# A decoder's first stage: channel halves added on VectorE before the layer norm's two sums

## What was changed

h of both halves is added on VectorE and the sum is split into a high and a low part; the mean is then two matmuls instead of four. In the same way the squares of both halves are added and then split, and the variance is two matmuls instead of four. ScalarE no longer writes the high part of the squares itself. The cast of h's second half now comes behind the sum, and the fc products wait for the low parts of h by themselves.

```diff
-        sq_parts, squares_parts = parts("sq", [P, 2, W]), parts("squares", [P, W])
+        sq_parts, squares_parts = parts("sq", [P, W]), parts("squares", [P, W])
+        sum_parts = parts("sum", [P, W])
...
             # tensor: mean(n)
                 for part in (1, 0):
-                    for m in range(2):
-                        pe.wait_ge((low_ready, high_ready)[part], 2 * n + m + 1)
-                        mm = pe.matmul(mean_ps[:], ones_r[:], hidden(n, m)[part], start=(part == 1 and m == 0), stop=(part == 0 and m == 1))
+                    pe.wait_ge((sum_low, sum_high)[part], n + 1)
+                    mm = pe.matmul(mean_ps[:], ones_r[:], sum_parts[part][:], start=(part == 1), stop=(part == 0))
             # tensor: variance(n)
                     pe.wait_ge((sq_low, sq_high)[part], n + 1)
-                    for m in range(2):
-                        mm = pe.matmul(var_ps[:], ones_r[:], sq_parts[part][:, m], start=(part == 1 and m == 0), stop=(part == 0 and m == 1))
+                    mm = pe.matmul(var_ps[:], ones_r[:], sq_parts[part][:], start=(part == 1), stop=(part == 0))
             # tensor: fc(n)
                 for m in range(2):
+                    pe.wait_ge(low_ready, 2 * n + m + 1)
             # scalar: body(n)
                 act.wait_ge(c_ready, n + 1)
-                act.activation(sq_parts[1][:], c[:], ACT.Square).then_inc(sq_high, 1)
                 act.activation(sq[:], c[:], ACT.Square).then_inc(sq_ready, 1)
             # vector: hidden(n, m)
+                if n:
+                    dve.wait_ge(low_ready, 2 * n - 1 + m)
                 dve.scalar_tensor_tensor(h[:, m], conv_ps[:, m], cols[:, m:m + 1], gate[:, m], ALU.add, ALU.mult).then_inc(h_ready, 1)
                 dve.wait_ge(h_ready, 2 * n + m + 1)
+                if m:
+                    if n == 0:
+                        dve.wait_ge(out_centred, 1)
+                    dve.tensor_tensor(sq[:, 1], h[:, 0], h[:, 1], ALU.add).then_inc(h_summed, 1)
+                    dve.wait_ge(h_summed, n + 1)
+                    dve.tensor_copy(sum_parts[1][:], sq[:, 1]).then_inc(sum_high, 1)
+                    dve.wait_ge(sum_high, n + 1)
+                    split_low(dve, sum_parts[0][:], sq[:, 1], sum_parts[1][:]).then_inc(sum_low, 1)
                 if n > 1:
                     dve.wait_ge(y_ready, n - 1)
                 dve.tensor_copy(h_parts[1][:, n % 2, m], h[:, m]).then_inc(high_ready, 1)
             # vector: body(n)
                 dve.wait_ge(sq_ready, n + 1)
-                split_low(dve, sq_parts[0][:], sq[:], sq_parts[1][:]).then_inc(sq_low, 1)
+                dve.tensor_tensor(sq[:, 0], sq[:, 0], sq[:, 1], ALU.add).then_inc(sq_summed, 1)
+                dve.wait_ge(sq_summed, n + 1)
+                dve.tensor_copy(sq_parts[1][:], sq[:, 0]).then_inc(sq_high, 1)
+                dve.wait_ge(sq_high, n + 1)
+                split_low(dve, sq_parts[0][:], sq[:, 0], sq_parts[1][:]).then_inc(sq_low, 1)
```

More of the change, by code:

```diff
@@ L232, in conv_mlp_stage @@
         fc_ready, scaled_ready, s_ready, y_ready = sem("fc_ready"), sem("scaled_ready"), sem("s_ready"), sem("y_ready")
+        sq_summed, h_summed, sum_high, sum_low = sem("sq_summed"), sem("h_summed"), sem("sum_high"), sem("sum_low")
         squares_ready, y_var_ready, y_log_ready, rstd_ready, normed = (
```

## What the kernel has to compute

```python
p = hidden_states @ in_proj_w.T
h, gate = (p[..., :I], p[..., I:])          # I = 256
conv = grouped_causal_conv(h, conv_w) + conv_b   # 4 taps, 8 groups
h = conv * silu(gate)
residual = h
hn = _layernorm(h, ln_g, ln_b)              # mean and variance over the 256 channels
m = silu(hn @ fc_w.T + fc_b) @ cproj_w.T + cproj_b
h = m + residual
return h @ out_w.T                          # followed by x + ..., and a layer norm over 128
```

## Where the time went without the edit

| | |
|---|---|
| time, median of 2 runs | 604.38 us (603.70 to 605.06) |
| the profiled execution's own time | 602.45 us |
| its span on the slowest core | 600.5 us |
| spans of the eight cores | 597.6 to 600.5 us |
| TensorE busy (matmul) | 553.4 us, 92% |
| VectorE, ScalarE, GpSimd busy | 378.2, 327.6, 222.2 us |

### Profiler output for the unedited kernel

How to read it: one execution, slowest core, us unless ns; L and a number is a source line. 1 busy time by engine, 2 the same in 40 slices (tenths; PEclk the granted TensorE clock), 3 DMA queues, 4 the chain that set the end, 5 groups by cost and what they waited for, 6 DMA issues and landing times. The chain is left out here.

```text
span 600.5 us, 11661 instructions; the slowest of 8 cores (597.6 to 600.5 us)
## 1 busy us (share of the span) xinstructions
PE 553.4 (92%) x4715; PEld 391.5 (65%) x4715; DVE 378.2 (63%) x704; ACT 327.6 (55%) x538; POOL 222.2 (37%) x219
## 2 busy tenths in 40 slices
PE   4999999988999999998999898898999997988997
PEld 2777777756677777776566553565578773645774
DVE  2555554669788878783488847899775523514554
ACT  3277777678677786774455337000044616755665
POOL 1436767816312333300055252032543000653553
PEclk9999999999999999999999999899999999899999
DMA  8920000002332222200000014000000000200000
GB/s 204 304 80 0 2 1 1 0 1 43 63 64 45 48 45 31 36 1 1 2 0 2 0 43 171 1 0 1 1 3 2 3 2 4 89 1 1 1 0 18
DMA packets 9732, 19.77 MB, mean 33 GB/s; under 512 B 4112, under 2 KB 5904, under 8 KB 8784
## 3 DMA queue, kind: packets, MB, share of 16 engines
q1 hardware_dynamic: 9680, 19.04, 12.8%
HBM read 15.11 MB, written 0.26 MB: 26 GB/s over the span
## 5 line engine op out<-in xcount | busy, mean ns | idle before, releaser
L727 POOL CAST s_Qbd<-s_Q 32x512 fp32r<-32x512 f32 x56 | 34.1, 608 | 71.0 <-ACT s_Q L685 68.0
L1130 DVE TENSOR_REDUCE s_top<-s_s_ps 128x16 f32<-128x1024 f32 x36 | 44.0, 1223 | 24.7 <-PE s_s_ps L900 16.2
L1055 ACT ACTIVATE s_E<-s_E 128x1024 f32<-128x1024 f32 x36 | 38.0, 1056 | 26.2 <-DVE s_E L1132 26.0
L934 PEld LDWEIGHTS s_o_ps<-s_Vbd,s_PT 128*64 128x64 f32 x1152 | 36.5, 138 | 17.9 <-ACT s_PT L1088 10.5
L1132 DVE TENSOR_TENSOR s_E<-s_s_ps,s_top 128x1024 f32<-128x1024 f32 x36 | 44.1, 1224 | 1.2
L934 PE MATMUL s_o_ps<-s_Vbd,s_PT 128*64 128x18 f32 x1152 | 40.1, 212 | 3.1 <-ACT s_PT L1088 3.1
L1374 POOL TENSOR_TENSOR s_h<-s_u,s_a 128x512 f32<-128x512 f32 x16 | 20.2, 1286 | 60.6 <-PE s_up_ps L1269 45.1
L2447 ACT ACTIVATE s_share<-s_E 128x128 f32<-128x128 f32 (+7 forms) x8 | 5.5, 693 | 66.5 <-DVE s_E L2575 66.5
L1088 ACT COPY s_PT<-s_t_ps 128x512 f32<-128x512 f32 x72 | 38.2, 582 | 6.2 <-PE s_t_ps L916 6.0
L900 PE MATMUL s_s_ps<-s_Kbd,s_Qbd 64*128 64x256 f32 x432 | 35.8, 297 | 6.0 <-DVE s_E L1132 4.5
L916 PE MATMUL s_t_ps<-ident,s_E 128*128 128x128 f32 x288 | 40.0, 283 | 0.0
(11 more groups left out here) (487 smaller groups left out, 1441.3 us busy)
## 6 DMA issues: line engine op xcount, KB each, us to landing
s_Kbd<-s_K SPq DMA_DIRECT2D x112, 32.0 KB
s_C<-in_ctxT SPq DMA_DIRECT2D x9, 256.0 KB, 3.1
others<-in_xT SPq DMA_DIRECT2D x1, 1792.0 KB, 13.6
s_raw_experts<-in_s_gate SPq DMA_DIRECT2D x1, 1280.0 KB, 8.6
s_raw_experts<-in_s_up SPq DMA_DIRECT2D x1, 1280.0 KB, 11.1
s_raw_experts<-in_s_down SPq DMA_DIRECT2D x1, 1280.0 KB, 7.5
s_w_down<-in_s_down SPq DMA_DIRECT2D x1, 1024.0 KB, 10.4
s_raw_experts<-in_s_gate SPq DMA_DIRECT2D x1, 1024.0 KB, 12.3
```

Of the source, the lines that this page charges most:

```text
L727: pool.tensor_copy(Qbd[rows, part, :, i % 2], Q[rows, part].bitcast(F32)).then_inc(placed, 1)
L934: mm = pe.matmul(o_ps[b * S:(b + 1) * S, hp * 2 * DV:(hp + 1) * 2 * DV], PT[:, tile * 4 + b * 2 + c, a * S:(a + 1) * S], Vbd[:, u, 2 * pr ...
L1055: act.activation(E[:, pr % 2], E[:, pr % 2], ACT.Exp, scale=DH ** -0.5).then_inc(exp_ready, 1)
L1130: dve.tensor_reduce(top[:, e], s, AX_X, ALU.max).then_inc(top_ready, 1)
```

## Timing with the edit

Run time went up by 1.9%.

The changed kernel takes 617.57 us (median of 11 runs, 612.2 to 620.94) against 604.52 us before (median of 10): the ratio is 1.0186, interval 1.0143 to 1.0229. The profiled execution took 614.07 us, with a span of 612.1 us on the slowest core (607.1 to 612.1 over the cores). It is slower, by about 11 us, where 5 us less was forecast.

What follows compares the result with a forecast made beforehand. The prediction took TensorE to bound the first stage. Per chunk it kept 0.46 us at the variance and 0.2 at the mean, times eight 5.3 us, giving 599.1 us, range 596.5 to 602.8.

Steps and rivals of the forecast that it cites:

- TensorE sets the pace, and a matmul of 512 columns is worth 0.23 us: First stage: TensorE busy all 14.00 us of the stretch; four matmuls take 0.92 us, 0.23 each.
- The variance chain takes 2.43 us against 2.42, so TensorE keeps its 0.46 us: First stage, variance: new add, cast and subtraction cost about what leaves, so TensorE keeps 0.46 us per chunk.
- The bound of 0.95 us: Variance chain on VectorE: the add and the subtraction of 512 columns were priced at most 0.95 us each.
- the saving named: Variance in the first stage: TensorE keeps 0.46 us per chunk from the matmuls that leave.
- The mean keeps about 0.2 of its 0.46 us, in every chunk: First stage, mean: TensorE waits 0 to 0.5 us for the low sum, keeping about 0.2 us in each of eight chunks.
- VectorE gets 2.5 to 3.5 us more work per chunk: First stage: VectorE's added work is 2.5 to 3.5 us per chunk, and it still fits.
- The cast of h behind the sums costs nothing, since its products come later: First stage: the cast of h moves behind the sums, but the products using it come half a chunk later.
- The way to a slower kernel that was named: First stage: VectorE, sharing buffers with GpSimd, takes 1.2 us per operation; TensorE waits over 1 us per chunk, at mean and variance; 608 us.
- Later stages don't change: Stages after the first: no change in time, so nothing added to the 5.3 us saving.

## Review

### Why the prediction was wrong: the new VectorE operations were priced as if they ran alone

The main cause of the outcome (ratio 1.0186, some 11 us slower) is that the change takes matmuls from TensorE and puts dependent VectorE operations in front of the ones that stay, and these operations are held up by GpSimd. With all operations kept and only GpSimd's put in another order, so that it stays clear of the squares, the ratio fell to 1.0053 and the first stage gave back 7.3 of the 9.5 us that it had lost (2.4 of the 7.3 at the start, where VectorE's casts and splits of two weights, no part of the change, ran free of GpSimd as well). Of the 9.5 us 3.9 are lost in the five middle chunks, 2.3 in the first and 2.9 at the last.

- *TensorE sets the pace, and a matmul of 512 columns is worth 0.23 us:* right. With the squares' operations kept clear of GpSimd, one chunk took 12.92 us, 0.8 us less than before; four matmuls are worth 0.92. (The weight load at 93.67 us, called the first mean matmul's, is the second's, the first being at 93.24; the matmuls after it start at 93.89, 94.12, 94.36 and 94.59, so the price holds.)
- *The variance chain takes 2.43 us against 2.42, so TensorE keeps its 0.46 us:* this step failed, and with it the sign. The add, the cast and the subtraction took 1.59, 0.72 and 1.65 us, 3.96 together, and TensorE waited 1.19 us for the last. The bound of 0.95 us was the mean of a group that held instructions from 0.69 to 1.73 us, some alone and some behind a GpSimd instruction; such a mean is no upper bound for an instruction put at another moment. The longest of the group, with the GpSimd instruction that it stood behind, and one beside which GpSimd ran nothing:

```profile
41.34 1.20 POOL L245 TENSOR_TENSOR s_x_low<-others,s_x_high 128x512 fp32r<-128x512 f32 x1
41.37 1.73 DVE L245 TENSOR_TENSOR s_squares_low<-s_squares,s_squares_high 128x512 fp32r<-128x512 f32 x1
...
123.87 0.69 DVE L245 TENSOR_TENSOR s_squares_low<-s_squares,s_squares_high 128x512 fp32r<-128x512 f32 x1
```

With GpSimd kept away by its order alone the three took 0.69, 0.43 and 0.69 us, and the wait went away in four of five chunks. With only the variance half of the change the kernel was slower by a ratio of 1.0040, and its slow chunks (14.6 us against 13.64) were the three in which GpSimd splits expert weights and the next x under the squares; the first, where it splits no expert weights, took 13.28 instead of 13.73, about the saving named.
- *The mean keeps about 0.2 of its 0.46 us, in every chunk:* in the middle chunks it was better, 0.35 us per chunk with the mean half alone. But the forecast multiplied one middle chunk by eight, and the first and the last chunk are different. With the mean half alone the start was 2.8 us longer and the last two chunks 3.8 us, more than the 1.8 us gained between them; that kernel had a ratio of 1.0083. In the first chunk nothing covers the new operations, the add first waits 0.59 us for matmuls that still read its buffer, and the operations also push the casts of two weights back; in the last two they stand directly before the mean and before the scaling that the residuals wait for.
- *The clock was not thought of.* The idle time in the first chunk (TensorE busy for 2.19 of 4 us) is followed by a fall to 1.2 GHz, which all eight cores show, two of eight before. Filling the idle time with spare matmuls kept the clock at 1.00 and gave back some 1.2 us of the start.
- *VectorE gets 2.5 to 3.5 us more work per chunk:* it got 30 us in all, 3.8 per chunk, since the new operations ran longer than priced.
- *The cast of h behind the sums costs nothing, since its products come later:* so far as the products go. But GpSimd's part follows that cast, and its work on the expert weights, 2 us later against the mean than before, now meets the squares. That is how I read the difference between three slow chunks with the variance half alone and five with both halves; no run moved the cast alone.
- *The way to a slower kernel that was named* (VectorE held up by GpSimd, 1.2 us an operation, waits over 1 us, 608 us) was the mechanism that came, at the variance, not the mean (1.3 us an operation, a wait of 1.19); but the range ended at 602.8 and left its 608 out. It also lacked the first and the last chunk.
- *Later stages don't change:* right, 470.0 us against 469.7.

With the first and last mean as before and GpSimd in another order the kernel came back to a ratio of 1.0026 (0.9982 to 1.0070). That run removes the middle chunks' waits and the sum's chain at the start, but it also gains 1.7 us at the start that the kernel before hadn't, and at the last chunk 1.4 us stay lost. The kernel before with GpSimd in the new order was not run, so how much of the change's own loss is left stays open.

### What to carry to other kernels

Before work is moved from a saturated engine to VectorE, look at what GpSimd does at the moment where the new operations will stand: on 512 columns, one that reads two SBUF operands took 0.69 us with GpSimd out of the way and up to 1.81 behind one of its instructions, and a cast 0.43 and, in one such place, 1.41. Count a saving per chunk only for the chunks of the steady state, and read the first and the last one's chain by itself, with the buffers that its operations take over: there this change lost 5.2 us where it had been credited with 1.3. A group's mean is not a bound; look at its shortest and longest.

### What the runs showed that was not expected

- VectorE and GpSimd held each other up by whole instructions: the split of 512 columns took 0.69 us alone and 1.65 behind GpSimd, more than a split of 1024 columns had taken on average (1.36). GpSimd's cast of 512 columns went from 0.61 to 1.07 us in the same way.
- Moving GpSimd off one chain put it on the next: with the squares clear, the cast of the sum went from 0.43 to 1.41 us, and the chunks after the first from 12.92 to 13.8 us or more.
- On core 0 the granted clock went from 1.00 to 0.50 at about 25 us, when TensorE had been working again for 1.5 us after a wait of 1.73 us, and it was still 0.59 on average from 32 to 36 us. With 15 spare matmuls in the idle places of that chunk it stayed at 1.00 from 20 to 36 us on all eight cores.
